# Alternating rotary and plain projection units, with the rotary exchange on 32-bit words

**Trace summary.** One profiled execution on the slowest core, in us unless ns is written; L12 is line 12 of the kernel. 1 busy time (PEld: TensorE's weight loads), 2 busy tenths in 40 slices (PEclk: granted clock), 3 DMA queues, 4 the chain that ended last, 5 costly groups with the idle time before them and its releaser, 6 DMA issues.

```text
span 626.4 us, 14705 instructions; the slowest of 8 cores (622.7 to 626.4 us)
## 1 busy us (share of the span) xinstructions
PE 561.1 (90%) x5152; PEld 263.7 (42%) x5152; DVE 359.8 (57%) x682; ACT 369.7 (59%) x460; POOL 69.0 (11%) x152
## 2 busy tenths in 40 slices
PE   1878888889999999999989999999999999997793
PEld 1534444444444444444434444444444444443241
DVE  7448689874685632263442336656564856564556
ACT  3122533336777778787868777566666766675350
POOL 3101201110112111111111110000101010101014
PEclk9988999979999999999999999999999999999898
DMA  8999502231011000007044011222222262110003
GB/s 221 174 211 186 132 31 52 51 79 41 18 35 20 18 1 2 1 3 135 1 69 71 1 36 55 72 71 79 64 77 70 80 207 101 38 37 6 0 2 136
DMA packets 27434, 42.01 MB, mean 67 GB/s; under 512 B 16722, under 2 KB 16850, under 8 KB 26852
## 3 DMA queue, kind: packets, MB, share of 16 engines
q1 hardware_dynamic: 24448, 28.84, 16.2%
q0 software_dynamic: 2016, 11.03, 10.7%
q10 hardware_dynamic: 900, 1.21, 0.6%
HBM read 40.03 MB, written 8.39 MB: 77 GB/s over the span
## 4 chain that ended last, share of the span: by engine, by line
PE 68%; DVE 13%; issue 10%; ACT 6%; DMA 2%; DVEq 1%; ACTq 0%; SPq 0%
PE psF L427 37%; PE psO L544 15%; PE psS L518 10%; ACT P L667 5%; PE psS L524 4%; DVE rot L762 2%; DVE rot L767 2%; PE psF L428 1%; DMA tgT<-tg 1%; DVE VA L741 1%; DMA QO<-x 1%; DVE wv L791 1%; DVE oc L848 1%; DVE oc L843 1%; DVE stats L724 1%
## 5 line engine op out<-in xcount | busy, mean ns | idle before, releaser
L667 ACT ACTIVATE P<-psS,biasc 128x1024 bf16<-128x1024 f32 (+1 forms) x320 | 297.9, 980 | 130.1 <-PE psS L524 65.0
L427 PE MATMUL psF<-xnT,wqk 128*64 128x512 bf16 x512 | 129.7, 396 | 7.4 <-DVE QO L763 2.6
L428 PE MATMUL psF<-xnT,wqk 128*64 128x512 bf16 x512 | 130.0, 397 | 0.0
L518 PE MATMUL psS<-QO,KT 64*128 64x512 bf16 (+3 forms) x640 | 104.2, 353 | 18.1 <-ACT P L667 16.9
L544 PE MATMUL psO<-P,VA 128*64 128x512 bf16 (+3 forms) x636 | 112.2, 351 | 1.1 <-DVE oc L842 1.1
L985 POOL TENSOR_SCALAR_AFFINE_SELECT P<-P 128x256 bf16<-128x256 bf16 x128 | 53.9, 431 | 521.3 <-ACT P L667 521.0
L544 PE MATMUL psO<-P,ones 128*64 128x512 bf16 (+3 forms) x636 | 110.2, 351 | 0.6 <-DVE oc L843 0.6
L427 PEld LDWEIGHTS psF<-xnT,wqk 128*64 128x64 bf16 x512 | 52.3, 113 | 69.0 <-issue 34.8
L427 PE MATMUL psF<-wqk,xnT 128*64 128x512 bf16 x256 | 65.3, 382 | 5.8 <-DVE wv L791 3.8
L427 PE MATMUL psF<-wv,xnT 128*64 128x512 bf16 x256 | 63.2, 388 | 4.2 <-DVE QO L763 3.1
L518 PEld LDWEIGHTS psS<-QO,KT 64*128 64x128 bf16 x640 | 28.1, 94 | 89.7 <-issue 81.4
(11 more groups left out here) (108 smaller groups left out, 666.9 us busy)
## 6 DMA issues: line engine op xcount, KB each, us to landing
wv<-x SPq DMA_DIRECT2D x12, 512.0 KB, 3.6
y<-wv SPq DMA_DIRECT2D x24, 256.0 KB, 2.0
QO<-x SPq DMA_DIRECT2D x8, 512.0 KB, 5.1
KT<-x SPq DMA_DIRECT2D x8, 512.0 KB, 5.9
wqk<-w_qk POOLq DMA_DIRECT2D x8, 512.0 KB, 20.9
wv<-w_v POOLq DMA_DIRECT2D x2, 1024.0 KB, 23.4
wqk<-w_ffT POOLq DMA_DIRECT2D x1, 2048.0 KB, 16.1
wqk<-w_o POOLq DMA_DIRECT2D x1, 2048.0 KB, 16.1
```

Source lines behind the costliest of these rows:

```text
L427: tensor.matmul(out[0:64, :], weights[:, 0:64], moving, start=start, stop=stop)
L428: return tensor.matmul(out[64:128, :], weights[:, 64:128], moving, start=start, stop=stop)
L518: mm = tensor.matmul(psS[:, lo + pre:lo + 512], KT[rows, kt:kt + 128], QO[rows, q + pre:q + 512], start=True, stop=not decay)
L667: scalar.activation(dst[:, :, pre:512], src[:, :, pre:512], AF.Exp, bias=biasc[:, 0:1], scale=0.125).then_inc(a_exp, 1)
```

**Timings so far.**

| | before |
|---|---|
| time, median of 3 | 630.28 us |
| the profiled execution | 627.97 us, span of its slowest core 626.4 us |
| TensorE matmul (PE) busy | 561.1 us, 90% |
| VectorE (DVE) busy | 359.8 us, 57% |
| ScalarE (ACT) busy | 369.7 us, 59% |
| shuffles (L767) | 32 of 684 ns, 21.9 us |
| psF waits for VectorE's rotary products (L763) | 5.7 us for QO, 3.0 us for KT |

**Reference program.**

```python
xn = _layernorm(x, axis=-1)
# attention: 16 heads of 64, causal, d = 1024, n = 2048
qkv = (xn @ w_qkv).reshape(b, n, 3, H, dh)
q = pi * _rotate(q, cos, sin) + (1.0 - pi) * q      # half of the heads are rotary
k = pi * _rotate(k, cos, sin) + (1.0 - pi) * k
scores = einsum('bhqd,bhkd->bhqk', q, k) * dh ** (-0.5) + bias   # causal, decay on half of the heads
s = einsum('bhqk,bhkd->bhqd', softmax(scores), v) -> [b, n, 1024] @ w_o
# gated feed-forward with 8 low-rank experts
gate = softmax(xn @ gate_w.T);  t = einsum('nh,erh->ner', xn, lora_U)
g = _silu(xn @ weight.T + einsum('ne,eor,ner->no', gate, lora_V, t) / 16)
x = x + s * g
```

**Patch.** Three things are changed. In chunk 0, after the first eight units (which stay), each rotary q or k unit is followed by a plain q, k or v unit; in the later chunks each plain q or k unit is followed by a rotary one, and v units stay behind them. The weight loads of groups 1 and 2 are issued as q of both groups, then k of both. The shuffle, which exchanges blocks of 16 partitions, reads and writes the same bytes as 32-bit words, 256 for each partition and not 512 of 16 bits. The loads of w_ff and w_o wait for the last unit of the new order that reads the weights they overwrite.

```diff
 def proj_units(c):
+    def v(i, half):
+        return "v", 4 * c + i, half
     if c == 0:
-        for half in range(2):
-            for p in range(4 * half, 4 * half + 2):
-                yield "q", c, p
-                yield "k", c, p
-            for i in range(4):
-                yield "v", i, half
-            for p in range(4 * half + 2, 4 * half + 4):
-                yield "q", c, p
-                yield "k", c, p
+        yield "q", c, 0
+        yield "k", c, 0
+        yield "q", c, 1
+        yield "k", c, 1
+        for i in range(4):
+            yield v(i, 0)
+        plain = [("q", c, 4), ("k", c, 4), ("q", c, 5), ("k", c, 5)] + [v(i, 1) for i in range(4)]
+        rotary = [(kind, c, p) for p in (2, 3, 6, 7) for kind in ("q", "k")]
+        for a, b in zip(rotary, plain):
+            yield a
+            yield b
     else:
-        for p in range(NPAIR):
-            yield "q", c, p
-            yield "k", c, p
+        plain = [(kind, c, p) for p in (0, 1, 4, 5) for kind in ("q", "k")]
+        rotary = [(kind, c, p) for p in (2, 3, 6, 7) for kind in ("q", "k")]
+        for a, b in zip(plain, rotary):
+            yield a
+            yield b
...
-                    vector.stream_shuffle(sw, u, SWAP).then_inc(v_sw, 1)
+                    vector.stream_shuffle(sw.bitcast(F32), u.bitcast(F32), SWAP).then_inc(v_sw, 1)
...
-        load_qk(1)
-        load_qk(2)
+        for k in range(2):
+            for g in range(1, 3):
+                lo = 4096 * g + 2048 * k
+                gpsimd.dma_start(wqk[:, lo:lo + 2048],
+                                 w_qk[:, lo:lo + 2048]).then_inc(d_wqk[2 * g + k], 16)
...
-            if loaded == 0 and UNITS_BY[s] > UNIT_AT["k", 3, 3]:
+            if loaded == 0 and UNITS_BY[s] > LAST_LOW:
...
-            if loaded == 1 and UNITS_BY[s] > UNIT_AT["k", 3, 7]:
+            if loaded == 1 and UNITS_BY[s] > LAST_HIGH:
```

More of the change, by code:

```diff
@@ L128, in proj_units @@
         for half in range(2):
-            for i in range(4 * c, 4 * c + 4):
-                yield "v", i, half
+            for i in range(4):
+                yield v(i, half)
 def out_units():
@@ L160 @@
 UNIT_AT = {u: n for n, u in enumerate(all_units())}
+LAST_LOW = max(UNIT_AT[kind, 3, p] for kind in ("q", "k") for p in range(4))
+LAST_HIGH = max(UNIT_AT[kind, 3, p] for kind in ("q", "k") for p in range(4, 8))
 UNIT_END = list(np.cumsum([PIECES[u[0]] for u in all_units()]))
@@ L987, in gpsimd_program @@
                                      fill=0.0).then_inc(p_mask, 1)
-            if loaded == 0 and UNITS_BY[s] > UNIT_AT["k", 3, 3]:
+            if loaded == 0 and UNITS_BY[s] > LAST_LOW:
                 loaded = 1
-                gpsimd.wait_ge(pe_fill, UNIT_AT["k", 3, 3] + 1)
+                gpsimd.wait_ge(pe_fill, LAST_LOW + 1)
                 gpsimd.dma_start(wff, w_ffT).then_inc(d_wff, 16)
-            if loaded == 1 and UNITS_BY[s] > UNIT_AT["k", 3, 7]:
+            if loaded == 1 and UNITS_BY[s] > LAST_HIGH:
                 loaded = 2
-                gpsimd.wait_ge(pe_fill, UNIT_AT["k", 3, 7] + 1)
+                gpsimd.wait_ge(pe_fill, LAST_HIGH + 1)
                 gpsimd.dma_start(wo, w_o).then_inc(d_wo, 16)
```

**Predicted.** TensorE was taken to set the end (561.1 of 626.4 us busy), VectorE often at 38 to 130 us. Waits 6.7, clock 2.3 and single wait about 1 us took 10 from 630.3, giving 620.3; predicted 620.5 us, between 614 and 627.

**Outcome.** The edit saved 0.92% of the run time.

The changed kernel takes 623.37 us (median of 4 runs), against 629.88 us before on the same chip (median of 4; 630.28 us is the figure of the first three). The ratio is 0.9908, with an interval of 0.9892 to 0.9923: about 5.8 us less. One of the four runs before, of 660.84 us, fell in a slower state of the chip, and all ratios leave such runs out. The profiled execution took 622.12 us, its slowest core, core 2, 620.6 us.

The account below looks back on a forecast made before the run.

Parts of the forecast that it names:

- VectorE's eviction of psF is what TensorE waits for, and lost clock comes with the longest wait: At 38 to 130 us: TensorE idles 8.9 us for VectorE; around the 3.1 us wait lost clock costs about 3.4 us more.
- 2.3 us of clock won back: Around the 3.1 us wait: two thirds of the clock lost there is taken back, 2.3 us.
- 6.7 us gone: At 38 to 130 us: alternating rotary and plain units leaves a quarter of TensorE's psF waits, 6.7 us gone.
- about 1 us from the single wait of 1.1 us beyond this stage: Beyond the 38 to 130 us stage: one TensorE wait of 1.1 us gives back about 1 us.
- mostly within the same waits: 32 cheaper shuffles free some 9 us of VectorE; only the share at 38 to 130 us counts, mostly within the same waits.
- the 6.2 us of waits for ScalarE's exponentials stay: TensorE's waits for ScalarE's exponentials, 6.2 us, are left unchanged.
- The rival, weight loads that come too late: Third and fourth groups' q weights wanted earlier: TensorE waits 6 us or so, time about 632 us; no chance of its own.

**Why the prediction held, and which of its steps did not.**

The forecast was 620.5 us (614 to 627), most likely a gain within 2%. Measured was 623.37 us, a gain of 5.8 us where 10 were forecast. The direction and the range held, in part by luck: the sum rested on the new order of the units, which is the smaller part of the gain, and gave the cheaper shuffle, the larger part, no term. Two of its terms failed, and one was too small.

**Main cause.** Between about 38 and 130 us VectorE is nearly as busy as TensorE (73.1 against 77.3 of these 92 us on the slowest core before), and TensorE waits 8.9 us for it at the psF banks. Exchanging the rotary halves as 256 words of 32 bits and not 512 of 16 makes each of the 32 shuffles 438 ns long in place of 684, 7.9 us less of VectorE's work, 3.9 us of it in this stretch (16 shuffles). This part alone, in the old order, took the kernel to 0.9921 and 0.9922 of before in two runs; the new order alone, with the old shuffle, took it to 0.995; the whole change to 0.9908 and, again, 0.9902. So the shuffle carries most of the gain. The two parts' gains overlap, since they shorten the same waits: about 5 us for the shuffle by itself, about 3 us for the order by itself, about 6 together. On top of the shuffle the order is worth about 1 us by the traces, which the times bear out but not beyond their intervals.

**Step that held: VectorE's eviction of psF is what TensorE waits for, and lost clock comes with the longest wait.** Before, TensorE waited 3.1 us near 125 us on all eight cores and the granted clock fell behind it on all eight (0.66 from 125 to 135 us on core 0, a mix of its two levels, 1.2 and 2.4 GHz). With the shuffle alone the wait was 2.6 us and the clock fell on 6 of 16 cores in two profiles; with the new order, 1.8 to 1.9 us, and on none. The length of one wait does not decide it alone: behind waits of 2.0 us near 87 us the clock fell on two of eight cores of the kernel before. The Trainium skill, page "TensorE: Matmul & The Clock Gate", section "HAM oscillation — how this bites in real kernels", tells of a kernel in which waits for a DMA between its bursts of matmuls send the clock back to half rate again and again. The rows agree, here with waits for VectorE: the clock fell behind every wait of 3.1 us, and behind those of 2.6 us on some cores only. Forecast was 2.3 us of clock won back, from one core and the wait near 125 us alone; the mean over the cores went from 4.9 to 1.7 us lost, 3.2 us: 2.1 us near 125 us, where nothing is lost now, and 1.1 us elsewhere.

**Step that failed: the order would leave only a quarter of the waits, "6.7 us gone".** Gone are 2.1 us of 8.9; three quarters stayed. The forecast took the waits for the work of four rotary units in a row, and compared a rotary and a plain unit (3.0 us of VectorE) with two projection units (3.5 us of TensorE). It named the statistics and unloads, but only as a remainder. In this stretch a row tile costs VectorE statistics (1.9 us) and a normalization (0.7 us), each pair of heads 0.8 us for the output and 1.2 us for unloading psO. In the changed kernel the 1.9 us wait near 98 us comes behind 2.7 us of such work, 96.65 to 99.36. An order of units spreads the rotary work but takes none away, and the lumps of other work stay. Cutting VectorE's work shows it: with the exchange cut to an eighth of its columns on top of the change, the waits fell from 6.8 to 3.8 us and the time to 0.9833 of before; with the row statistics and normalization cut for the later row tiles, to 5.1 us and 0.9781. So both the rotary work and the other work feed the waits that the change left.

**Step that failed: "about 1 us from the single wait of 1.1 us beyond this stage".** It gave nothing: the wait is 1.1 us on every core of every kernel measured. The trace of the changed kernel shows why, with TensorE's row and the two rotary products that it waits for:

```profile
316.31 0.38 PE L436 MATMUL psF<-wv,xnT 128*64 128x512 bf16 x1 [1.14 <-DVE KT L772]
```

```profile
314.88 0.69 DVE L771 TENSOR_TENSOR rot<-psF,trig 128x512 bf16<-128x512 f32 x1 [0.77 <-PE psF L437]
315.48 0.68 DVE L772 TENSOR_TENSOR KT<-psF,trig 128x512 bf16<-128x512 f32 x1
```

VectorE had been idle for 0.77 us and was not late. The unit in between, for the gate, is short (its matmuls have 136 columns and start from 314.53 to 314.94 us), so TensorE wants the bank back before the two products, which neither the order nor the shuffle shortens, have read it.

**Step that failed: the freed VectorE time would act "mostly within the same waits" and had no term of its own in the sum.** Its size was well put (0.4 us forecast for a shuffle, 0.44 measured; 9 us in all forecast, 7.9 measured), but it was treated as help to the order, while it was the larger part. The Trainium skill, page "VectorE: DVE Perf Modes", section "The perf-mode tier table (the rule you actually need)", has the stream shuffle at one element per cycle for bf16 and for fp32. The rows agree that its time goes by elements: 684 ns for 512 of 16 bits, 438 ns for 256 of 32 bits and, with the exchange cut short, 185 ns for 32 of them, which is 0.96 and 1.13 ns for an element. The Trainium skill, same page, section "The TRN2 errata — SBUF-src ops pay a fixed extra latency per instruction", says that moving bf16 data as 32-bit integers halves VectorE's time; here it became 0.64 of it. By the three times, some 150 to 190 ns of each shuffle (an estimate) do not shrink with its elements.

**Step that held in its number, with its cause not seen: "the 6.2 us of waits for ScalarE's exponentials stay".** They did stay (mean 6.9 before, 6.7 after), but they are in large part VectorE's matter too. ScalarE waits for VectorE's variances before it gets to the exponentials, 31.6 us in all between 38 and 130 us on the changed kernel's slowest core. With the statistics and normalization cut short, TensorE's waits for ScalarE fell from about 7 to 2.6 us.

**The rival, weight loads that come too late, did not happen.** No core of any variant waited for a DMA between 38 and 130 us, and with the loads put back in the old order the kernel took 0.992 of before, the projection stretch (first to last q or k matmul) 293.9 us against 293.4.

**The sum as it came out**, mean over the cores of the projection stretch: waits for VectorE 2.1 us (forecast 6.7), clock 3.2 us (forecast 2.3), the single wait nothing (forecast 1), and waits for the unloading of psO after 130 us, which the forecast did not have, 0.9 us (1.7 before, 0.8 after). That is 6.2 us, beside 6.1 us measured.

**What to carry to other kernels.**

Where an engine is late in a stretch, add up all that it does in that stretch and put it against the engine that waits; compare one kind of work only after that. A reordering moves the lumps and takes no work away; here it gained about 3 us by itself, and work taken away from the late engine about 5 us. So try the cheapest instruction form first: an exchange of 16-bit data by partitions can go as 32-bit words. When a wait is put down to one engine, look at what that engine itself had waited for just before.

**What the runs showed that I had not expected.**

A small cut in work gave much here: 246 ns off a shuffle, 32 times, is 7.9 us of VectorE and nearly 5 us of the whole kernel, though VectorE is busy only 57% of the span.

The clock behind one and the same wait differs from core to core: with a wait of 2.6 us on all 16 core profiles of the shuffle alone, it fell on 6 and held on 10. Since the slowest core sets the time, such a wait can cost more than its mean: with 6 of 16 cores losing about 1.7 us each the mean is 0.6 us, but in both executions the slowest core, with 621.7 and 623.3 us, was one that had the loss.

Cutting the row statistics and normalization by about 1.4 us for each of the later row tiles gained some 8 us on the changed kernel (0.9908 to 0.9781), more than cutting the exchange did (to 0.9833), and through ScalarE more than through the banks that I was watching: TensorE's waits for ScalarE fell by 4.2 us, those for VectorE at psF by 1.7 us. How much of that a correct kernel could have, by moving the statistics elsewhere, was not tried.
